# Load order, masks made on chip, and reordered engine programs in a decoder layer on 8 cores

### Which function is being tuned?

```python
q, k, v = (LN(x) @ W.T + b for W, b in ((Wq, bq), (Wk, bk), (Wv, bv)))
x = x + softmax(causal(q @ k.T / 16)) @ v
h = LN(x) @ ctx.T                       # 64 context rows of 256
x = x + (gelu(h) * h) @ ctx             # exact gelu
xh = LN(x) @ H                          # Hadamard, 256 x 256
x = x + quantise4(xh) @ ternary(Wffn).T # 4 bits per row; -1, 0, 1 times a row's scale
```

### Which lines change?

Loads: both halves of the first x go first, then key and query weights; the value weights wait for the second half of x and the key weights, the second x for the query weights; the ternary weights go ahead of `late`. The float16 identity and the causal mask, 128 of the 640 columns of `late` before, are made by GpSimd in the first microseconds. VectorE normalises all four first tiles. TensorE does the first eight transposes ahead of the combined products, and both halves' query products before those with the low parts. The lists of all engines are in a new order also later; the diff leaves out those of them from the cross attention on.

```diff
         cT_sb = sb("cT_sb", [P, KC, (B + 1) * F], F32)
         idf_sb = sb("idf_sb", [P, P], F32)
         bias_sb = sb("bias_sb", [P, KC], F32)
-        late_sb = sb("late_sb", [P, C + 3 * P], F32)
+        late_sb = sb("late_sb", [P, C + 2 * P], F32)
+        idh_sb = sb("idh_sb", [P, P], F16)
+        msk_sb = sb("msk_sb", [P, P], BF16)
         idf, bq_sb = idf_sb[:], bias_sb[:]
         bv_sb, had = late_sb[:, 0:C], [late_sb[:, C:C + P], late_sb[:, C + P:C + 2 * P]]
-        idh = late_sb[:, C + 2 * P:C + 2 * P + P // 2].bitcast(F16)
-        msk = late_sb[:, C + 2 * P + P // 2:C + 3 * P].bitcast(BF16)
+        idh, msk = idh_sb[:], msk_sb[:]
 
 
         m_hi = sb("m_hi", [P, KC, C], F16)
...
 
 
-        consts_ready, identity_ready, warm_ready = sem("consts_ready"), sem("identity_ready"), sem("warm_ready")
+        consts_ready, identity_ready, mask_ready, warm_ready = (
+            sem(n) for n in ("consts_ready", "identity_ready", "mask_ready", "warm_ready"))
         m_psum, w_psum, wf_psum = sem("m_psum"), sem("w_psum"), sem("wf_psum")
         b_norm, k_norm, q_norm, bqk_total = (sem(n) for n in ("b_norm", "k_norm", "q_norm", "bqk_total"))
         wv_norm, wv_total = sem("wv_norm"), sem("wv_total")
@@ -277,18 +279,18 @@
...
                 tiles = slice(h * NH, (h + 1) * NH)
                 sp.dma_start(xb[b][:, tiles], x[b][:, tiles]).then_inc(ld_x[b][h], 16)
 
+            x_half(0, 0)
+            x_half(0, 1)
             sp.dma_start(wk_sb[:], wk).then_inc(ld_wk, 16)
             sp.dma_start(wq_sb[:], wq).then_inc(ld_wq, 16)
-            x_half(0, 0)
-            x_half(0, 1)
+            sp.wait_ge(ld_x[0][1], 16)
+            sp.wait_ge(ld_wk, 16)
+            sp.dma_start(wvT_sb[:], wvT).then_inc(ld_wv, 16)
             sp.wait_ge(ld_wq, 16)
-            sp.wait_ge(ld_x[0][0], 16)
-            sp.dma_start(wvT_sb[:], wvT).then_inc(ld_wv, 16)
-            sp.wait_ge(ld_x[0][1], 16)
             x_half(1, 0)
             x_half(1, 1)
+            sp.dma_start(wfT_sb[:], wffnT).then_inc(ld_wf, 16)
             sp.dma_start(late_sb[:], late).then_inc(ld_late, 16)
-            sp.dma_start(wfT_sb[:], wffnT).then_inc(ld_wf, 16)
             sp.dma_start(cT_sb[:].rearrange("p k f -> p (k f)"), ctxT).then_inc(ld_cT, 16)
             for j in range(2):
                 sp.dma_start(ctx_sb[j * F:(j + 1) * F], ctx_kv).then_inc(ld_ctx, 16)
@@ -319,6 +321,14 @@
                 pool.wait_ge(consts_ready, 1)
                 nc.gpsimd.affine_select(idf, ones[:], [[-1, P]], ALU.is_equal, 0.0, base=0, channel_multiplier=1)\
                     .then_inc(identity_ready, 1)
+
+            def constants_for_scores():
+
+                nc.gpsimd.affine_select(idh, ones[:], [[-1, P]], ALU.is_equal, 0.0, base=0, channel_multiplier=1)\
+                    .then_inc(mask_ready, 1)
+                pool.wait_ge(warm_ready, 1)
+                nc.gpsimd.affine_select(msk, warm[:, 0:P], [[-1, P]], ALU.is_ge, MASKED, base=0, channel_multiplier=1)\
+                    .then_inc(mask_ready, 1)
 
             def input_rstd(b, h, shifted):
 
@@ -336,11 +346,6 @@
                                                   ALU.mult, ALU.mult)
                 ins.then_inc(shift0_ready, 1)
 
-            def normalise_input(b, i):
-
-                nc.gpsimd.tensor_scalar(xn0[b][:, i, :], xb[b][:, i, :], st0[b][:, i, 1:2], rstd0[b][:, i:i + 1],
-                                        ALU.subtract, ALU.mult).then_inc(xn0_ready[b][i], 1)
-
             def value_lo(j):
 
                 pool.wait_ge(v_full_ready, j + 1)
@@ -405,22 +410,21 @@
                         .then_inc(tern_ready, 1)
 
             constants()
+            constants_for_scores()
             input_rstd(0, 0, ())
-            normalise_input(0, 1)
             input_rstd(0, 1, ())
-            normalise_input(0, 3)
             input_rstd(1, 0, (0, 1))
+            weights_abs_sum()
             input_rstd(1, 1, (2, 3))
-            weights_abs_sum()
             input_with_bias(0, 0)
             input_with_bias(0, 1)
             input_with_bias(1, 0)
+            input_with_bias(1, 1)
             ternary_weights()
             ternary_levels()
...
@@ -570,51 +574,51 @@
                                      bias=unrnd[:, 0:1]).then_inc(qT_ready, 1)
 
             act.dma_start(bias_sb[:], bias).then_inc(ld_bias, 16)
+            bias_norm()
             key_weights_norm()
             query_weights_norm()
-            bias_norm()
+            input_hi(0, 1)
+            input_hi(0, 0)
             m_high(0)
             m_high(1)
             value_weights_norm()
-            input_hi(0, 0)
-            input_hi(0, 1)
             value_weights_hi()
             query_hi(0, 0)
             query_hi(0, 1)
             value_hi(0, 0)
+            weights_abs()
             normalise_input(1, 0)
             normalise_input(1, 1)
-            weights_abs()
             value_hi(0, 1)
+            input_hi(1, 0)
+            exp_bias(0, 0)
             normalise_input(1, 2)
-            exp_bias(0, 0)
             exps(0, 0)
-            input_hi(1, 0)
+            normalise_input(1, 3)
+            exps(0, 1)
             prob_hi(0, 0)
-            exps(0, 1)
-            normalise_input(1, 3)
+            exp_bias(0, 1)
             input_hi(1, 1)
-            exp_bias(0, 1)
+            prob_hi(0, 1)
+            exps(0, 2)
             weight_levels()
-            exps(0, 2)
+            value_full(1, 0)
             exps(0, 3)
-            prob_hi(0, 1)
             query_hi(1, 0)
-            value_full(1, 0)
             query_hi(1, 1)
             value_hi(1, 0)
             prob_hi(0, 2)
+            value_hi(1, 1)
+            value_full(1, 1)
+            exp_bias(1, 0)
             prob_hi(0, 3)
-            value_full(1, 1)
-            value_hi(1, 1)
-            exp_bias(1, 0)
             exps(1, 0)
             exps(1, 1)
             normalise(0)
+            prob_hi(1, 0)
             exp_bias(1, 1)
-            prob_hi(1, 0)
+            prob_hi(1, 1)
             exps(1, 2)
-            prob_hi(1, 1)
             exps(1, 3)
...
@@ -854,16 +858,18 @@
 
             warm_rows()
             input_stats(0, 0)
-            m_scales()
             input_stats(0, 1)
             normalise_input(0, 0)
-            query_scales()
+            normalise_input(0, 1)
             normalise_input(0, 2)
+            normalise_input(0, 3)
+            m_scales()
+            input_lo(0, 1)
+            input_lo(0, 0)
             m_low(0)
             m_low(1)
-            input_lo(0, 0)
             wv_scales()
-            input_lo(0, 1)
+            query_scales()
             value_weights_lo()
             input_stats(1, 0)
             query_lo(0, 0)
@@ -873,33 +879,33 @@
             maximum(0, 0)
             maximum(0, 1)
             value_lo(0, 1)
+            ternary_scale()
+            ternary_step(0)
             maximum(0, 2)
-            ternary_scale()
             input_lo(1, 0)
-            weight_scale()
-            ternary_step(0)
+            ternary_step(1)
             maximum(0, 3)
             output_scale(0, 0)
-            ternary_step(1)
             prob_lo(0, 0)
+            weight_scale()
             input_lo(1, 1)
+            prob_lo(0, 1)
+            attended(0, 0)
+            query_lo(1, 0)
+            query_lo(1, 1)
+            attended(0, 1)
+            attended_stats(0)
+            maximum(1, 0)
+            prob_lo(0, 2)
+            maximum(1, 1)
             output_scale(0, 1)
-            query_lo(1, 0)
-            prob_lo(0, 1)
-            query_lo(1, 1)
-            attended(0, 0)
-            attended(0, 1)
-            maximum(1, 0)
-            attended_stats(0)
-            maximum(1, 1)
-            prob_lo(0, 2)
             prob_lo(0, 3)
             maximum(1, 2)
+            output_scale(1, 0)
             maximum(1, 3)
-            output_scale(1, 0)
             prob_lo(1, 0)
+            prob_lo(1, 1)
             attended(0, 2)
...
@@ -1050,7 +1056,7 @@
 
             def scores(b, i):
 
-                pe.wait_ge(ld_late, 16)
+                pe.wait_ge(mask_ready, 2)
                 w = (i + 1) * P
...
                 low = rounded[u][:].bitcast(BF16).rearrange("p n (c h) -> p n c h", h=2)
-                pe.wait_ge(ld_late, 16)
+                pe.wait_ge(mask_ready, 2)
                 pe.wait_ge(round_ready, tiles_until(u))
...
@@ -1177,50 +1183,49 @@
             keep_warm()
             keep_warm()
             keep_warm()
-            combined_weights(1, 0)
-            keep_warm()
-            weights_sums()
-            combined_weights(0, 0)
-            combined_weights(0, 1)
-            combined_weights(1, 1)
-            query_bias()
             keep_warm()
             input_transposes(0, 0)
             input_transposes(0, 1)
-            wv_sum()
             input_transposes(0, 2)
             input_transposes(0, 3)
+            combined_weights(0, 0)
```

(76 more changed lines are left out.)

### What does the profiler show before the change?

One profiled execution on the slowest core, in us unless ns is written; L12 is line 12 of the kernel. 1 busy time (PEld: TensorE's weight loads), 2 busy tenths in 40 slices (PEclk: granted clock), 3 DMA queues, 4 the chain that ended last, 5 costly groups with the idle time before them and its releaser, 6 DMA issues.

```text
span 65.1 us, 1346 instructions; the slowest of 8 cores (62.5 to 65.1 us)
## 1 busy us (share of the span) xinstructions
PE 57.9 (89%) x442; PEld 44.2 (68%) x442; DVE 45.9 (71%) x125; ACT 42.9 (66%) x98; POOL 38.7 (59%) x80
## 2 busy tenths in 40 slices
PE   2999965599999999979999999999999999989810
PEld 0336943467888748858985889775666999968600
DVE  1000494977097969985999779999587897899940
ACT  2545055170489795399987997799967188999300
POOL 4000089601605999069908992876889989787700
PEclk9999999955999999999999999999999999999996
DMA  0494159896000000000000000000000000000493
GB/s 0 159 275 151 60 180 185 257 277 219 19 0 0 0 0 0 0 0 5 0 5 10 5 0 0 0 0 0 0 10 0 0 0 0 0 0 0 165 343 137
DMA packets 2470, 4.01 MB, mean 62 GB/s; under 512 B 416, under 2 KB 800, under 8 KB 2464
## 3 DMA queue, kind: packets, MB, share of 16 engines
q1 hardware_dynamic: 2320, 3.93, 19.8%
q10 hardware_dynamic: 144, 0.00, 0.1%
HBM read 2.88 MB, written 1.05 MB: 60 GB/s over the span
## 4 chain that ended last, share of the span: by engine, by line
PE 57%; DVE 12%; DMA 9%; ACT 8%; POOL 6%; issue 2%; SPq 1%
PE bank L947 38%; DMA x<-in_x 9%; POOL xn L341 4%; PE bank L1098 4%; PE bank L1127 3%; PE bank L1077 3%; PE bank L1135 2%; POOL rstd L329 2%; ACT L550 2%; DVE tern_p L744 2%; DVE xT_lo L773 2%; PE bank L1002 2%; ACT qT L569 2%; PE bank L1113 2%; ACT xn L540 2%
## 5 line engine op out<-in xcount | busy, mean ns | idle before, releaser
L664 DVE BATCH_NORM_STATS2 st<-x 128x6 f32<-128x512 f32 x10 | 7.0, 696 | 6.2 <-DMA x<-in_x 6.1
L329 POOL TENSOR_TENSOR rstd<-var,mhalf 128x2 f32<-128x2 f32 x4 | 2.9, 720 | 7.0 <-DVE var L676 6.8
L364 POOL TENSOR_TENSOR rstd<-var,mhalf 128x2 f32<-128x2 f32 (+1 forms) x10 | 6.5, 654 | 0.8
L953 PE MATMUL bank<-warm 128*128 128x512 bf16 x12 | 5.2, 589 | 1.2 <-DVE warm L668 1.2
L391 POOL TENSOR_TENSOR sums<-x 128x256 f32<-128x256 f32 (+1 forms) x10 | 6.0, 617 | 0.3
L947 PE MATMUL bank<-v_hi,pT_hi 128*128 128x256 f16 x20 | 5.5, 274 | 0.0
L947 PE MATMUL bank<-v_lo,pT_hi 128*128 128x256 f16 x20 | 5.5, 273 | 0.0
L947 PE MATMUL bank<-v_hi,pT_lo 128*128 128x256 f16 x20 | 5.5, 273 | 0.0
L383 POOL TENSOR_TENSOR xv<-x,late_sb 128x512 f32<-128x512 f32 x4 | 5.0, 1269 | 0.0
L526 ACT ACTIVATE prob<-bank,ebias,exp_scale 128x128 f32<-128x128 f32 (+3 forms) x8 | 4.9, 615 | 0.1
L947 PE MATMUL bank<-xT_hi,q_hi 128*128 128x128 f16 (+3 forms) x16 | 4.7, 299 | 0.0
(11 more groups left out here) (137 smaller groups left out, 178.1 us busy)
## 6 DMA issues: line engine op xcount, KB each, us to landing
x<-in_x SPq DMA_DIRECT2D x4, 256.0 KB, 5.5
out_y<-yout SPq DMA_DIRECT2D x3, 256.0 KB, 2.1
late_sb<-in_late SPq DMA_DIRECT2D x1, 320.0 KB, 6.3
wk_sb<-in_wk SPq DMA_DIRECT2D x1, 256.0 KB, 3.2
wq_sb<-in_wq SPq DMA_DIRECT2D x1, 256.0 KB, 3.9
wvT_sb<-in_wvT SPq DMA_DIRECT2D x1, 256.0 KB, 3.1
wfT_sb<-in_wffnT SPq DMA_DIRECT2D x1, 256.0 KB, 6.7
ctx_sb<-in_ctx_kv SPq DMA_DIRECT2D x2, 128.0 KB, 6.1
```

The costliest lines, as they stand in the source:

```text
L329: ins = nc.gpsimd.tensor_tensor(rstd0[b][:, tiles], var0[b][:, tiles], mhalf[:, tiles], ALU.pow)
L364: link(nc.gpsimd.tensor_tensor(rstd[k][u][:], var[k][u][:], mhalf[:, 0:n], ALU.pow))
L664: return nc.vector.bn_stats(dst.rearrange("p i s -> p (i s)"), src[:, first:first + 2, :].rearrange("p i c -> p c i"))
L953: mm(WF_BANK[:], warm[:, 0:P], warm[:], start=True, stop=True)
```

### How fast was the old version?

| | |
|---|---|
| time of the profiled execution | 66.81 us |
| its span on the slowest core (core 1); all cores | 65.1 us; 62.5 to 65.1 us |
| busy: TensorE matmul, VectorE, ScalarE, GpSimd | 57.9, 45.9, 42.9, 38.7 us |
| chain that ended last, by engine | TensorE 57%, VectorE 12%, DMA 9%, ScalarE 8%, GpSimd 6% |

### What did the forecast say?

TensorE's wait for its first query products, delayed by first x, was taken to set the end. A surviving lead of 1.6 to 2.0 us, about 1 us of spared half clock and zero for later lists: 67.5 minus 2.8, 64.7 us, range 62.9 to 66.8.

### What happened to the run time?

The kernel now needs 2.0% less time.

The kernel after took 66.26 us (median of 27 runs, 64.75 to 67.57), the kernel before 66.9 us (median of 26, 66.09 to 68.26); the ratio is 0.980, 95% interval 0.974 to 0.986. The ratio leaves disturbed executions out and the medians keep them, so the medians lie closer together. The profiled execution took 66.01 us, its slowest core 64.3.

The account below looks back on a forecast made before the run.

Parts of the forecast that it names:

- What bounds the start: TensorE, nearly always busy from 12.7 to about 61 us, waits for first x; GpSimd's last tile at 12.5 us releases the transposes.
- Which part of the change moves it: Swapping the loads, first x ahead of the key and query weights, was to bring the first query product 2.1 us earlier.
- The masks made on chip: Masks leave a load that was never waited for; counted as nothing.
- The first query product near 10.7 us: At TensorE's start: transposes done near 8 us, weights then end the wait, first query product near 10.7 us against 12.8.
- The lead, 2.1 us: First query product on TensorE 2.1 us earlier, near 10.7 us against 12.8.
- Three quarters of a lead survive: From start to end of a core's span, about three quarters of a lead survives: 2.1 us becomes 1.6 to 2.0.
- The half clock: Query products on TensorE: a denser start may spare some cores the half clock, about 1 us more on the slowest.
- The adverse case of the prediction: Late weights idle TensorE from 8 to 10.7 us, half clock on all cores, new order costs 2 us: 68.2 us; slower 0.05.
- The later lists count as zero: Rearranged lists of the kernel's middle: counted as zero, with an error of 1 us.
- The sum, 2.8 us: Whole kernel: the predicted total gain, 67.5 minus 2.8, giving 64.7 us.
- the range: Whole kernel's time: 62.9 to 66.8 us around the forecast of 64.7.
- the forecast of a gain over 2%: Whole kernel faster by over 2%: chance 0.77, against 0.18 within 2% and 0.05 slower.

### Why was the prediction right, and where its reasons were not?

The main cause of the measured gain is that VectorE normalises the two tiles that GpSimd had. In the kernel before, GpSimd spent 1.24 us on one of them ahead of the second reciprocal root and 1.36 us on the other ahead of the last transposes; VectorE needs 0.40 us each. With this part alone, loads and all other lists as before, the kernel took 65.53 us, a ratio of 0.981 (0.964 to 0.998), beside 0.980 for the whole change. The profiled executions say the same: TensorE's last product began at a median of 59.98 us over the cores of the kernel before, at 58.03 with this part alone and at 58.47 with the whole change. With this part alone undone in the kernel after it took 70.28 us beside 67.39 of the kernel before.

- **What bounds the start (held).** The prediction said that TensorE's first query product sets the end and that the last normalised tile from GpSimd releases it. From the first score product to TensorE's last one every core of the kernel before needed 41.85 us, whatever its lead, and the slowest core of the kernel after 42.07. The longest such stretch of the kernel after, 43.35 us, was on a core whose ScalarE had waited 1.22 us for the ternary weights, which the new lists want earlier.
- **Which part of the change moves it (failed).** The prediction named GpSimd's last tile as the wait and then gave the gain to the load order. The new load order alone took 69.7 us beside 67.39; the new lists with the old loads 69.11 beside 66.71. Only together are they neutral: the kernel after has its first query product at a median of 10.6 us, the kernel before with VectorE's normalising at 10.8, and the time ratios, 0.980 and 0.981, cannot tell the two apart, though the interval of the second, 0.964 to 0.998, would hide a per cent. The masks made on chip, which the prediction put at nothing, were not run alone; TensorE began its first mask product in the kernel before without a wait, and the masks are among the parts that together came to nothing.
- **The first query product near 10.7 us (held, with luck).** Six cores had it at 10.34 to 10.85. The landings were near the forecast as well: the second half of x was there by 4.7 to 5.2 us on six cores (5.1 was said), the key weights by 6.5 to 7.1 us on all (7.3 was said). But on these cores the weights' landing did not set the start, as the prediction had it: TensorE's own work, eight transposes, eight product parts, sums and bias, ran without a long gap from 6.2 to 10.3 us.
- **The lead, 2.1 us (mis-sized).** It was taken from the slowest core of before, put at 12.8 us where the trace has 12.94, to a core of after without any late load. The medians of the cores moved by 1.3 us, 11.9 to 10.6. The slowest core of after began at 13.23 us, later than any of before.
- **Three quarters of a lead survive (failed as a rule).** It was read from the spans of two cores of the kernel before, the slowest, core 1, and the fastest, core 5. TensorE's last product came 3.39 us later on core 1 than on core 5, exactly the lead at the scores (19.82 and 16.43, 61.67 and 58.28), so TensorE loses none of it. Behind that product core 1 took 3.4 us and core 5 4.2 for the last rows and stores; on the eight cores of the kernel after this took 3.5 to 4.1, and core 5's delay of 2.7 us against core 1 at the last product was still 2.5 in the spans.
- **The half clock (half right).** The prediction counted about 1 us for query products that a denser start would spare the half clock. It left the query products, 5 cores of 8 before at 6.2 to 6.9 us for the stage, all of the kernel after at 5.5. It was not spared: on the slowest core it moved to the product of the weights, where TensorE had idled 1.25 us for a late half of x, and cost about 1.6 us. With three more products of zeros ahead of the transposes no core in four executions was above 63.2 us and the kernel took 64.94 us. The adverse case of the prediction, TensorE idle and then at half clock on all cores, had this mechanism; in 25 of 28 executions one to four cores were long enough for it (63.4 us or more). 44 of those 48 cores had a lowered mean clock, which fits but does not prove it, as a later stretch at 0.81 lowers the mean of some cores too.
- **The later lists count as zero (held).** With the old ones from the scores on the kernel took 66.2 us, with the new ones 66.26.

The sum, 2.8 us of 67.5, was about twice what came: 1.3 us on 66.9 by the ratio. The time lay in the range because its high end allowed for that, and the forecast of a gain over 2% is left undecided by a ratio of 0.980 with an interval of 0.974 to 0.986. The Trainium skill, in "GPSIMD Engine Reference" (its opening), says that VectorE is roughly twice as fast at ordinary elementwise work; the traces have 1.24 to 1.38 us against 0.40, three times, and they decide.

### What carries over to other kernels?

When a wait has two ways out, an earlier load and a faster engine, try the engine alone first: it was worth the whole gain here (0.981 against 0.980), and the rebuilt load order with its lists nothing that could be measured. Loads and the lists that consume them are one decision: the new loads with the old lists cost 3%, the new lists with the old loads 4%, the latter with VectorE's normalising already in them. Where a start depends on loads whose landing varies by core, look at the slowest core's idle time on TensorE ahead of its dense work, and fill it.

### What was unexpected of the hardware?

- The second half of the first x, issued in the same way on all cores, was ready for VectorE by 4.7 us on core 0 and only at 5.86 and 6.03 us on cores 5 and 7 of one execution. Against the median first query product of 10.6 us core 7 of this execution lost 1.1 us and core 5 2.6, since only core 5 was granted half clock afterwards.
- A short gap can be dear: on core 5 of the kernel after, 1.25 us of idle time were followed by half clock and 3.66 us for products that took 2.14 at full clock. Cores 1 and 7 of the same execution idled 1.27 us and kept the full clock, so the gap alone does not decide it.
- Cores 0 to 3, one die, met a third level. Windows of TensorE from 18 to 20 us in the kernel after, core 0 and then core 3:

```profile
18.00:20.00 2.00, 2.00 (x11) 0.81 0.03 8
```

```profile
18.00:20.00 2.00, 2.00 (x12) 0.81 0.00 0
```

  Cores 4 to 7, on the other die, had 1.00 there and ran the same products. The Trainium skill, in "TensorE: Matmul & The Clock Gate" (The HAM clock gate), tells of a limiter that takes a whole die to 13/16 of the clock when three of its cores run dense products; the level of 0.81 agrees, and that it came to one die whole. That three cores with dense products are enough is not borne out here: the other die had four and kept 1.00, and on the first the clock was back at 1.00 by 24 us with the engine still busy. None of these cores was the slowest.
- The records grant the clock 1.00 from the start, yet the products of zeros on core 5 of the kernel after began 0.43 us apart up to the eleventh, as their weight loads show:

```profile
2.07 0.15 PEld L959 LDWEIGHTS bank<-warm 128*128 128x128 bf16 x1 [0.28 <-issue]
2.50 0.15 PEld L959 LDWEIGHTS bank<-warm 128*128 128x128 bf16 x1 [0.28 <-issue]
2.93 0.15 PEld L959 LDWEIGHTS bank<-warm 128*128 128x128 bf16 x1 [0.28 <-issue]
```

Eleven of them took 4.73 us there and 3.86 us on core 1 of the same execution, so the recorded clock of the first microseconds does not tell their true rate. What it was is left open.
